# Order of the expert loads on the SyncE queue: gate, rows and up of one block, then down of the block before

## The chip, the cores and the metric

One core of a Trainium2 chip runs the whole kernel. The metric is the device time of one execution in microseconds (us); lower is better. Before the change three runs gave 1422.96, 1424.73 and 1426.99 us, so the median is 1424.73 us.

## What is computed

The kernel is one layer of three parts on 4 x 128 latent rows of width 512. The first two (cross attention over a context of 4 x 2048 rows, then a linear attention) are not touched. The third is a mixture of experts, and the change lies there:

```
shared = silu(flat @ sg) * (flat @ su) @ sd
probs = softmax(flat @ router_w)            # 8 experts
topk_p, topk_i = top_k(probs, 2)            # two experts for each token
topk_p = topk_p / (sum(topk_p) + 1e-09)
h  = silu(flat @ wg[e]) * (flat @ wu[e])    # for each expert e
eo = h @ wd[e]
out = shared + sum over e of cw[:, e] * eo  # cw holds topk_p
```

All data are 32-bit floats. The gate and up products are made with each operand split in a high and a low part (three matmuls instead of one), the down product with one matmul.

## The kernel before

The 512 tokens are sorted by expert into 15 blocks of 128 rows: block 0 to 7 belong to experts 1 to 8, and 7 spare blocks hold what does not fit (their expert is read at run time from the tile `owner`). GpSimd writes the tokens' rows into `row_scratch` in HBM (the scatter, eight indirect transfers, semaphore `scattered`), and SyncE reads a block's 128 x 512 rows back into a ring of three buffers (in the profile `row_room<-row_scratch`, 256 KB).

Each block needs three weight matrices of 512 x 512, 1024 KB each. Gate and up matrices are "units" (block j has unit 3 + 2j for gate, 4 + 2j for up). A unit lands in one of four raw buffers (unit number modulo 4). ScalarE copies its high part (`split_high`, L1582), VectorE subtracts to get the low part (`split_low`, L1647, semaphore `split_lo`), and then the raw buffer is free again. The raw buffers bear older names: `late_room` and `up_raw` hold gate matrices of even and odd blocks, `gate_raw` and `down_raw` hold up matrices of even and odd blocks. So `up_raw<-in_gate` is the gate load of an odd block. Down matrices go unsplit into a ring of three (`late_room`, `wo_room`, `wo_room`).

TensorE works in passes. In pass p it makes the gate product of block p (L1860, with transposes of block p-1's hidden rows between), then the up product of block p (L1874) with the transposes of the rows of block p+1 between, then the down product of block p-1 (L1894). Ahead of the up product it waits for the rows of block p+1:

```
pe.wait_ge(split_lo, v + 1)
if j + 1 < BLOCKS:
    pe.wait_ge(rows_landed[(j + 1) % 3], 16 * ((j + 1) // 3 + 1))
```

ScalarE splits the gate matrix of block p+1 at the start of pass p, and the up matrix of block p+1 after the rows of block p+1 have been turned, late in pass p. At a pass's end it copies the down result (L1628) and stores it to HBM (L1631, 256 KB).

SyncE issues all the loads in program order, and it waits where it stands. `load_unit` (L1514) waits until the unit four before it has been split. `load_rows` (L1524) waits until the rows three blocks before have been turned. `load_down(j)` (L1519) waits until the down product of block j-3 is made, which is the end of pass j-2. So the order in which these three are written sets both when a load may start and what stands before it.

Of the kernel before, what the change touches and what calls it, by code (L numbers as in the profile page):

```python
# [47 lines left out]
BLOCKS = EXPERTS + EXTRAS  # L48
LATE = 2
GATE, UP, DOWN = range(3)  # L50
# [1356 lines left out]
def experts(nc, d, keep):  # L1407
    with ExitStack() as ctx:
# [96 lines left out]
        def unit_of(j, w):  # L1505
            return 3 + 2 * j + w
# [3 lines left out]
        @block.sync  # L1510
        def _(sp):
            def load_unit(v, expert):
                sp.wait_ge(split_lo, v - 3)
                sp.dma_start(raw[v % 4], d[WEIGHTS[(v - 3) % 2]][expert]).then_inc(raw_landed[v % 4], 16)  # L1514

            def load_down(j, expert):
                if j >= 3:
                    sp.wait_ge(e_down_done, j - 2)
                sp.dma_start(down[j % 3], d["down"][expert]).then_inc(down_landed[j % 3], 16)  # L1519

            def load_rows(j):
                if j >= 3:
                    sp.wait_ge(rows_turned, j - 2)
                sp.dma_start(rows[:, j % 3, :], d["row_scratch"][j * P:(j + 1) * P, :]).then_inc(rows_landed[j % 3], 16)  # L1524

            expert_of = {j: j + 1 for j in range(EXPERTS)}

            def find_expert(j):
                if j >= EXPERTS:
                    s = j - EXPERTS  # L1530
                    expert_of[j] = sp.value_load(owner[0:1, s:s + 1], min_val=1, max_val=EXPERTS)

            load_unit(unit_of(0, UP), 1)
            load_unit(unit_of(1, GATE), 2)
            load_down(1, 2)
            load_unit(unit_of(1, UP), 2)
            load_unit(unit_of(2, GATE), 3)
            sp.wait_ge(scattered, 16 * 2 * BATCH)
            load_rows(0)
            load_rows(1)  # L1540
            sp.wait_ge(owner_ready, 1)
            for j in range(2, BLOCKS):
                if j > 2:
                    find_expert(j)
                    load_unit(unit_of(j, GATE), expert_of[j])
                load_unit(unit_of(j, UP), expert_of[j])
                load_rows(j)
                load_down(j, expert_of[j])
            for b in range(BATCH):
                sp.wait_ge(out_ready, b + 1)  # L1550
                sp.dma_start(d["out"][b], y[:, b, :]).then_inc(y_stored, 16)
            sp.wait_ge(y_stored, 16 * BATCH)
# [489 lines left out]
```

## Time and profile before

| | before |
|---|---|
| device time, median of 3 runs (lowest to highest) | 1424.73 us (1422.96 to 1426.99) |
| span of the profiled execution, first to last instruction | 1426.5 us (the page lists no other time of this execution) |
| TensorE busy | 1379.3 us (97%) |
| VectorE, ScalarE, GpSimd busy | 852.6, 795.9, 832.1 us |
| expert passes, 1274.0 to 1401.5 us: TensorE busy | 121.50 of 127.50 us |
| the same stretch: busy share of the DMA engines, rate | 0.88, 328 GB/s |
| mean granted TensorE clock | 0.993 of full |

Times in the profile are counted from the start of the span. The 97% is an average over the whole kernel; the change touches only the last seventh of it, so that stretch is to be read by itself. "DMA share" is how busy the 16 DMA engines were, and GB/s what they moved.

### The profile page before, as it was taken

To read this page: it belongs to the slowest core of one execution; us is meant where nothing else is said; L and a number is where in the kernel's file an instruction comes from. 1 tells how busy PE (TensorE), PEld (TensorE's weight loads), DVE (VectorE), ACT (ScalarE), POOL (GpSimd) and SP (SyncE) were. 2 spreads that over 40 slices of the span, in tenths; PEclk is the share of its full clock that TensorE was granted. 3 is DMA by queue.
4 is the path that set the end of the run, shared out by engine and by line. 5 is a ranking of instruction groups with operands and counts; after the bars stand their busy time and mean duration, and the time that the engine had idled before them with its cause. 6 is when DMAs were issued, how large, how long until landed. Compare 5 with 4: busy or idle time off the path is not lost. (4 is left out here: it accounts for less than half of the span.)

```text
span 1426.5 us, 23291 instructions
## 1 busy us (share of the span) xinstructions
PE 1379.3 (97%) x8758; PEld 1128.3 (79%) x8758; DVE 852.6 (60%) x1422; ACT 795.9 (56%) x1237; POOL 832.1 (58%) x721
## 2 busy tenths in 40 slices
PE   5899999999999999999999999999999998999998
PEld 3578888888888888888888888888888576866654
DVE  6355656566665556666556566556555666657554
ACT  3356656666656666566666566666556413346552
POOL 3267767777767777767777677777666443200002
PEclk9999999999999999999999999999999999899999
DMA  6567776666676676666676756667688435569984
GB/s 239 188 112 132 115 138 104 126 117 134 117 137 119 111 130 115 131 129 119 111 131 114 138 111 130 126 118 122 118 179 125 148 126 184 205 242 347 369 312 146
DMA packets 115230, 218.08 MB, mean 153 GB/s; under 512 B 13360, under 2 KB 49200, under 8 KB 108976
## 3 DMA queue, kind: packets, MB, share of 16 engines
q1 hardware_dynamic: 111968, 209.00, 65.6%
q0 software_dynamic: 1280, 4.20, 0.9%
q10 hardware_dynamic: 1872, 3.41, 0.6%
q8 instruction: 70, 1.15, 0.4%
q14 instruction: 40, 0.33, 0.1%
HBM read 132.67 MB, written 16.78 MB: 105 GB/s over the span
## 5 line engine op out<-in xcount | busy, mean ns | idle before, releaser
L608 POOL TENSOR_TENSOR p_parts<-probs,p_parts 128x512 fp32r<-128x512 f32 x256 | 340.6, 1349 | 248.3 <-ACT p_parts L666 248.3
L666 ACT ACTIVATE p_parts<-probs 128x512 fp32r<-128x512 f32 x256 | 147.7, 625 | 237.7 <-PE banks L976 237.6
L792 DVE TENSOR_TENSOR probs<-banks,probs 128x1024 f32<-128x1024 f32 x128 | 156.7, 1224 | 146.1 <-ACT probs L672 146.1
L696 ACT ACTIVATE probs<-probs 128x1024 f32<-128x1024 f32 x128 | 135.9, 1061 | 140.3 <-POOL probs L615 140.3
L928 PE MATMUL banks<-wv_hi,x_hi 128*128 128x512 f32 x512 | 207.3, 405 | 4.6 <-PEq L170 4.6
L929 PE MATMUL banks<-wv_lo,x_hi 128*128 128x512 f32 x512 | 201.9, 394 | 0.0
L943 PE MATMUL banks<-x_hi,wk_hi 128*128 128x512 f32 x512 | 201.8, 394 | 0.0
L930 PE MATMUL banks<-wv_hi,x_lo 128*128 128x512 f32 x512 | 200.7, 392 | 0.0
L945 PE MATMUL banks<-x_hi,wk_lo 128*128 128x512 f32 x512 | 199.7, 390 | 0.0
L944 PE MATMUL banks<-x_lo,wk_hi 128*128 128x512 f32 x512 | 199.4, 389 | 0.0
L972 PE MATMUL banks<-p_parts,v_hi 128*65 128x128 f32 x1024 | 191.8, 224 | 0.0
L976 PE MATMUL banks<-p_parts,v_hi 128*65 128x128 f32 x1024 | 191.1, 223 | 0.0
L974 PE MATMUL banks<-p_parts,v_lo 128*64 128x128 f32 x1024 | 191.0, 223 | 0.0
L615 POOL TENSOR_SCALAR probs<-probs 128x1024 f32<-128x1024 f32 x128 | 156.8, 1225 | 15.9 <-DVE probs L792 11.5
L912 PE MATMUL banks<-queries,keys 128*128 128x256 f32 x1024 | 149.2, 288 | 0.8 <-DMA keys<-wo_room 0.8
L974 PEld LDWEIGHTS banks<-p_parts,v_lo 128*64 128x64 f32 x1024 | 138.9, 136 | 11.8 <-issue 0.6
L972 PEld LDWEIGHTS banks<-p_parts,v_hi 128*65 128x65 f32 x1024 | 139.6, 136 | 5.3 <-issue 0.5
L976 PEld LDWEIGHTS banks<-p_parts,v_hi 128*65 128x65 f32 x1024 | 139.2, 136 | 0.0
L672 ACT ACTIVATE probs<-banks 128x1024 f32<-128x1024 f32 x128 | 128.8, 1006 | 4.6 <-PE banks L912 4.6
L912 PEld LDWEIGHTS banks<-queries,keys 128*128 128x128 f32 x1024 | 129.6, 189 | 1.6 <-DMA keys<-wo_room 1.5
L930 PEld LDWEIGHTS banks<-wv_hi,x_lo 128*128 128x128 f32 x512 | 96.6, 189 | 21.7
L928 PEld LDWEIGHTS banks<-wv_hi,x_hi 128*128 128x128 f32 x512 | 97.0, 189 | 19.8 <-issue 5.4
(296 smaller groups left out, 2683.6 us busy)
## 6 DMA issues: line engine op xcount, KB each, us to landing
queries<-q_scratch SPq DMA_DIRECT2D x256, 128.0 KB, 6.5
keys<-wo_room SPq DMA_DIRECT2D x128, 256.0 KB, 5.6
keys<-turned_odd SPq DMA_DIRECT2D x128, 256.0 KB, 5.6
row_room<-in_ctx SPq DMA_DIRECT2D x64, 256.0 KB, 6.4
wo_room<-in_down SPq DMA_DIRECT2D x10, 1024.0 KB, 7.9
late_room<-in_gate SPq DMA_DIRECT2D x8, 1024.0 KB, 8.7
gate_raw<-in_up SPq DMA_DIRECT2D x8, 1024.0 KB, 10.2
up_raw<-in_gate SPq DMA_DIRECT2D x7, 1024.0 KB, 7.9
```

The source lines that it names most:

```text
L608: nc.gpsimd.tensor_tensor(p_parts[:, 1, j, :], probs[:, pair % 2, j, :], p_parts[:, 0, j, :].bitcast(F32), ALU.subtract).then_inc(p_lo_rea ...
L615: nc.gpsimd.tensor_scalar(mine, mine, CLIP / SCALE, -CLIP / SCALE, ALU.min, ALU.max).then_inc(clipped, 1)
L912: mm = nc.tensor.matmul(ps_s[:, j, i], keys[:, slot, 2 * (pair % 2) + j, i * P:(i + 1) * P], queries[:, pair % QUERY_SLOTS, j], start=True ...
L928: nc.tensor.matmul(out, x_hi[:, buf, k, cols], wv_hi[:, k, heads], start=(k == 0), stop=False)
L929: nc.tensor.matmul(out, x_hi[:, buf, k, cols], wv_lo[:, k, heads], start=False, stop=False)
L930: mm = nc.tensor.matmul(out, x_lo[:, buf, k, cols], wv_hi[:, k, heads], start=False, stop=(k == KT - 1))
L943: nc.tensor.matmul(ps_k, wk_hi[:, k, cols], x_hi[:, buf, k, :], start=(k == 0), stop=False)
L944: nc.tensor.matmul(ps_k, wk_hi[:, k, cols], x_lo[:, buf, k, :], start=False, stop=False)
L945: mm = nc.tensor.matmul(ps_k, wk_lo[:, k, cols], x_hi[:, buf, k, :], start=False, stop=(k == KT - 1))
L972: nc.tensor.matmul(sums[:, j, :], v_hi[:, i, 2 * m + j, :], p_parts[:, 0, j, cols], start=(i == 0), stop=False)
L974: nc.tensor.matmul(sums[0:DHEAD, j, :], v_lo[:, i, 2 * m + j, :], p_parts[:, 0, j, cols], start=False, stop=False)
L976: mm = nc.tensor.matmul(sums[:, j, :], v_hi[:, i, 2 * m + j, :], p_parts[:, 1, j, cols], start=False, stop=(i == ROW_TILES - 1))
```

## The change

The first loads and the loop of SyncE are written in another order. No load is added or taken away, and no other engine's code is changed.

```diff
             load_unit(unit_of(0, UP), 1)
             load_unit(unit_of(1, GATE), 2)
-            load_down(1, 2)
             load_unit(unit_of(1, UP), 2)
             load_unit(unit_of(2, GATE), 3)
+            load_down(1, 2)
             sp.wait_ge(scattered, 16 * 2 * BATCH)
             load_rows(0)
             load_rows(1)
+            load_rows(2)
+            load_unit(unit_of(2, UP), 3)
             sp.wait_ge(owner_ready, 1)
-            for j in range(2, BLOCKS):
-                if j > 2:
+            for j in range(3, BLOCKS + 1):
+                if j < BLOCKS:
                     find_expert(j)
                     load_unit(unit_of(j, GATE), expert_of[j])
-                load_unit(unit_of(j, UP), expert_of[j])
-                load_rows(j)
-                load_down(j, expert_of[j])
+                    load_rows(j)
+                    load_unit(unit_of(j, UP), expert_of[j])
+                load_down(j - 1, expert_of[j - 1])
```

On the SyncE queue at the start of the experts, before the change (the first row is the up load of block 0, `row_room` are the rows of blocks 0, 1 and 2; square brackets name the semaphores that SyncE waits for ahead of the row):

```order
L1514 DMA gate_raw<-in_up 128x2048 [waits split_lo]
L1514 DMA up_raw<-in_gate 128x2048 [waits split_lo]
L1519 DMA wo_room<-in_down 128x2048
L1514 DMA down_raw<-in_up 128x2048 [waits split_lo]
L1514 DMA late_room<-in_gate 128x2048 [waits split_lo]
L1524 DMA row_room<-row_scratch 128x512 [waits scattered]
L1524 DMA row_room<-row_scratch 128x512
L1514 DMA gate_raw<-in_up 128x2048 [waits split_lo,owner_ready]
L1524 DMA row_room<-row_scratch 128x512
L1519 DMA wo_room<-in_down 128x2048
```

The same place in the changed kernel:

```order
L1514 DMA gate_raw<-in_up 128x2048 [waits split_lo]
L1514 DMA up_raw<-in_gate 128x2048 [waits split_lo]
L1514 DMA down_raw<-in_up 128x2048 [waits split_lo]
L1514 DMA late_room<-in_gate 128x2048 [waits split_lo]
L1519 DMA wo_room<-in_down 128x2048
L1524 DMA row_room<-row_scratch 128x512 [waits scattered]
L1524 DMA row_room<-row_scratch 128x512 x2
L1514 DMA gate_raw<-in_up 128x2048 [waits split_lo]
```

The down load of block 1 (`wo_room`) now stands behind the gate load of block 2 (`late_room`), right ahead of the wait for the scatter, and the down load of block 2 has left this place.

Further on, on the same queue and before the change, the loads from down of block 3 to down of block 4:

```order
L1519 DMA late_room<-in_down 128x2048 [waits e_down_done]
L1514 DMA late_room<-in_gate 128x2048 [waits split_lo]
L1514 DMA gate_raw<-in_up 128x2048 [waits split_lo]
L1524 DMA row_room<-row_scratch 128x512 [waits rows_turned]
L1519 DMA wo_room<-in_down 128x2048 [waits e_down_done]
```

In the changed kernel, from gate of block 4 to gate of block 5:

```order
L1514 DMA late_room<-in_gate 128x2048 [waits split_lo]
L1524 DMA row_room<-row_scratch 128x512 [waits rows_turned]
L1514 DMA gate_raw<-in_up 128x2048 [waits split_lo]
L1519 DMA late_room<-in_down 128x2048 [waits e_down_done]
L1514 DMA up_raw<-in_gate 128x2048 [waits split_lo]
```

Gate and rows of a block now stand ahead of the down load (with its wait for TensorE) that stood ahead of them, the rows stand ahead of the up load, and the down load is the last of its group.

## Rows read from the trace of the kernel before

**Rows 1.** The page: the span and the engines' busy time.
```profile
span 1426.5 us, 23291 instructions
```

**Rows 2.** Stretches by pass: us, busy PE, PEld, DVE, ACT, POOL, clock, DMA share, GB/s.
```profile
1283.80:1293.70 9.90, 9.90 (x42) 6.57 (x42) 6.02 (x5) 6.04 (x7) 0.00 (x0) 1.00 0.95 351
1293.70:1304.40 10.70, 10.04 (x41) 6.53 (x40) 10.42 (x19) 5.97 (x7) 0.00 (x0) 1.00 0.97 386
...
1355.40:1370.60 15.20, 11.66 (x41) 7.61 (x40) 5.95 (x5) 5.88 (x6) 0.00 (x0) 0.89 0.75 272
```

**Rows 3.** Timeline of ScalarE: the copy that starts at each pass's end.
```profile
1273.99 0.60 ACT L1628 ACTIVATE row_room<-ps_y 128x512 f32<-128x512 f32 x1 [1.04 <-PE ps_y L1894]
...
1283.83 0.60 ACT L1628 ACTIVATE row_room<-ps_y 128x512 f32<-128x512 f32 x1 [1.04 <-PE ps_y L1894]
...
1401.51 0.60 ACT L1628 ACTIVATE row_room<-ps_y 128x512 f32<-128x512 f32 x1 [1.04 <-PE ps_y L1894]
```

**Rows 4.** The chain that ended last, around the passes: start, us, what.
```profile
1285.51 11.83 DMA row_room<-row_scratch
...
1310.75 0.87 PE ps_y L1829 x8
```

**Rows 5.** Waits of TensorE from 1264 to 1402 us: total, times, longest.
```profile
PE ps_up L1782 <- DVE x_lo L1647: 3.5, 1, 3.5
PE ps_up L1782 <- DMA row_room<-row_scratch: 2.5, 3, 1.1
```

**Rows 6.** Timeline of TensorE: the first up matmul of a pass that waited.
```profile
1297.48 0.47 PE L1782 MATMUL ps_up<-x_hi,rt_hi 128*128 128x512 f32 x1 [0.66 <-DMA row_room<-row_scratch]
...
1362.10 0.47 PE L1782 MATMUL ps_up<-x_hi,rt_hi 128*128 128x512 f32 x1 [3.54 <-DVE x_lo L1647]
```

**Rows 7.** Timeline of SyncE's issues, in the passes: start, us of the issue.
```profile
1273.99 0.33 SPq L1519 DMA_DIRECT2D late_room<-in_down  x1
1274.36 0.43 SPq L1514 DMA_DIRECT2D late_room<-in_gate  x1
1275.30 0.33 SPq L1514 DMA_DIRECT2D gate_raw<-in_up  x1
1275.68 0.52 SPq L1524 DMA_DIRECT2D row_room<-row_scratch  x1
...
1347.77 1.54 SPq L1524 DMA_DIRECT2D row_room<-row_scratch  x1
```

**Rows 8.** DMA issues from 1346.5 to 1348 us: count, size, us to landing.
```profile
down_raw<-in_up SPq DMA_DIRECT2D x1, 1024.0 KB, 13.8
...
row_room<-row_scratch SPq DMA_DIRECT2D x1, 256.0 KB, 14.2
```

**Rows 9.** Timeline of VectorE: low parts of an up and a gate matrix.
```profile
1272.98 2.29 DVE L1647 TENSOR_TENSOR x_hi<-gate_raw,x_hi 128x2048 fp32r<-128x2048 f32 x1 [1.11 <-ACT x_hi L1582]
1277.02 2.29 DVE L1647 TENSOR_TENSOR x_lo<-up_raw,x_lo 128x2048 fp32r<-128x2048 f32 x1 [1.74 <-ACT x_lo L1582]
```

**Rows 10.** Stretches of 2 us, columns as in Rows 2.
```profile
1326.00:1328.00 2.00, 2.00 (x12) 1.56 (x11) 0.28 (x2) 1.90 (x1) 0.00 (x0) 1.00 0.89 202
...
1332.00:1334.00 2.00, 2.00 (x6) 0.94 (x5) 0.89 (x2) 1.72 (x1) 0.00 (x0) 1.00 1.01 427
```

**Rows 11.** DMA queues from 1239.0 to 1243.0 us: packets, MB, share.
```profile
q1 hardware_dynamic: 95, 0.78, 81.0%
```

**Rows 12.** DMA queues from 1243.4 to 1249.2 us: packets, MB, share.
```profile
q0 software_dynamic: 480, 1.57, 66.9%
```

**Rows 13.** Timeline of SyncE's issues at the start of the experts.
```profile
1238.75 0.33 SPq L1514 DMA_DIRECT2D late_room<-in_gate  x1
1249.24 0.80 SPq L1524 DMA_DIRECT2D row_room<-row_scratch  x2
```

**Rows 14.** DMA issues from 1249 to 1250 us: count, size, us to landing.
```profile
row_room<-row_scratch SPq DMA_DIRECT2D x2, 256.0 KB, 2.7
```

**Rows 15.** Timeline of TensorE: the rows of block 0 are turned.
```profile
1253.97 0.60 PE L1787 MATMUL ps_gate<-ident,row_room 128*128 128x128 f32 x4
```

## The prediction

> **What bounds the kernel now.** I read the page first for the span, 1426.5 us [rows 1], and then only the stretch in which the experts run, since no other engine's program and no load outside it changes. There I asked of each pass how long it is when nothing disturbs it, and what made the others longer.
>
> The stretches by pass show TensorE busy for the whole of an undisturbed pass, 9.90 of 9.90 us, and VectorE and ScalarE for some 6 us of it [rows 2]. The copy of the down result marks each pass's end: 1273.99, 1283.83, and twelve passes after the first mark 1401.51 [rows 3]. So an undisturbed pass takes 1283.83 - 1273.99 = 9.84 us, and twelve take 118.08. The twelve took 1401.51 - 1273.99 = 127.52 us. Of the 9.44 more, 0.87 is eight transposes that one pass has in addition [rows 4]. That leaves 8.57 us of delay in four passes.
>
> What is waited for: TensorE's list of waits names the rows three times, 2.5 us in all, and once the low part of a gate matrix, 3.5 us [rows 5]. I take the fourth for the rows as well. The up product that waited 3.54 us began at 1362.10 [rows 6]; the rows of that batch were issued at 1347.77 [rows 7] and landed 14.2 us later, at 1361.97 [rows 8], and the code waits for them right there. The low part that the list names belongs to the gate matrix of the next block, which this product doesn't use; it merely ended at about that time. The chain shows the plain case: rows issued at 1285.51, landed at 1297.34 [rows 4], up product at 1297.48 [rows 6]. The waits listed sum to 6.0 us, the delay to 8.57: in the pass with the long wait the granted clock is 0.89 on average [rows 2], so some matmuls behind that wait ran at the lower level, 1.2 of 2.4 GHz, and the busy time of the waiting passes is up (11.66 against 9.90).
>
> Why the rows come last: at a pass's end SyncE issues down, gate, up and rows at 1273.99, 1274.36, 1275.30 and 1275.68 [rows 7]. The rows are 256 KB behind three loads of 1024 KB, and they are the first of the four that TensorE needs. The need is 3.1 us into the pass after the next: 1297.48 - 0.66 = 1296.82 [rows 6] against a pass start at 1283.83 + 9.84 = 1293.67 [rows 3]. From the issue that is 9.84 + 3.1 - 1.7 = 11.2 us, and the rows took 11.83 and 14.2 us to land where TensorE waited. That is the margin that is missing.
>
> **The change, part by part.** No instruction is added; the same loads go out in another order.
>
> *Gate and rows ahead of the down load.* Gate of block p+3 now stands behind down of block p+1 and waits only for its raw buffer, that is for the split of gate p+1 in pass p. VectorE ends that split at 1277.02 + 2.29 = 1279.31 [rows 9], 5.3 us into the pass (which began at 1273.99). The rows follow at about 5.7 us. They are needed two passes and 3.1 us after that pass began: 19.68 + 3.1 - 5.7 = 17.1 us from issue to need, in place of 11.2, with one 1024 KB load ahead of them in place of three. The longest landing that the traces show, 14.2 us, fits. All four waits go: -8.57 us, the clock's loss with them. On the blocks whose expert is read from `owner`, SyncE does that reading while it would wait for the split anyhow, so I cost it at nothing; uncovered, it would make gate and rows leave later by as much, out of the margin below.
>
> *Up, then down.* Up of block p+3 still waits for the split of up p+1, which ends at 1272.98 + 2.29 = 1275.27, 1.3 us after a pass's end [rows 9], so it leaves when it did. VectorE begins on an up matrix at 1272.98, 1.0 us ahead of a pass's end [rows 9], and ScalarE's part stands ahead of that (I estimate it at the same 2 us): 19.68 - 3.0 - 1.3 = 15.4 us from issue to need, against 13.8 us for the slowest up load [rows 8]. Down leaves 1.7 us later than before and has more than two passes. Gate is begun on VectorE 3.0 us into a pass [rows 9], on ScalarE some 2.3 us earlier, so it has 19.68 + 0.7 - 5.3 = 15.1 us. What is late next, if anything, is up or gate: 1.3 us to spare on the slowest landing, and 15.1 - 11.8 = 3.3 us on one like that of rows 4.
>
> *DMA rate.* A block moves 3 x 1024 + 2 x 256 KB = 3.67 MB with its store of the down result; in 9.84 us that is 373 GB/s. Two rows bound what the engines can give: 427 GB/s over 2 us in the middle of a batch [rows 10], which needs 8.6 us for a block, and 351 GB/s at a share of 0.95 over a pass [rows 2], which needs 10.5 us. In between stands 386 GB/s over 10.7 us [rows 2], 9.5 us for a block. The low figures hold the start of each batch: 202 GB/s in the 2 us after a batch's first issues [rows 10]. Now loads are issued twice in each pass, mid-pass and at its end, so the queue should seldom run dry. I take 9.5 us, below 9.84: no cost. At the other end 0.6 us a pass would be lost, over twelve passes 7.9, less the margin of 3.3 us.
>
> The Trainium skill speaks against that ("DMA: Bandwidth & Descriptors", Specifications): it gives HBM some 358 GB/s for each core. By that a block would need 10.25 us and twelve passes would lose 4.9 us more than here. The trace's 386 GB/s over a whole pass is above it, so I don't put it in the sum.
>
> *The start.* Down of block 1 used to leave long before the scatter; now it goes out right behind gate of block 2, issued at 1238.75 [rows 13], while GpSimd scatters. From 1239.0 to 1243.0 only the SyncE queue moved anything, 0.78 MB [rows 11]; 1.57 MB of the scatter moved only after that [rows 12], and SyncE could issue the first rows at 1249.24 [rows 13]. Another 1024 KB ahead of the scatter is 2.5 us at 427 GB/s: first rows issued at 1251.7, landed 2.7 us later [rows 14] at 1254.4, where TensorE turned them at 1253.97 without a wait [rows 15]. Cost 0.4 us. Bounds: 0 if the two queues share, and 4 us if the second load goes as slowly as the first (6.6 us to landing) with nothing gained elsewhere. I take 0.4, since the rows show the scatter standing still and the slow part of a load is its start, which is not repeated back to back.
>
> The skill has the queues share ("DMA: Bandwidth & Descriptors", Queues, rings and completion order: each DMA engine goes round robin between the queues that have work). By that the cost is 0 in place of 0.4. The trace does not look like it in those 4 us.
>
> *Sum.* 1426.5 - 8.57 + 0.4 = 1418.3 us for the profiled execution, a gain of 8.2. That execution lies 1.8 us above the median, 1424.73. If all of the 1.8 is a longer delay in the passes, the new median is 1418.3; if none of it, 1416.5. I take 1417.4.
>
> **The rivals.**
>
> *The slow stretch comes again, on another load.* The pass with 5.36 us of the delay (15.20 against 9.84 [rows 2]) had a batch that was 2 to 4 us slower than the others. If the same happens when an up load is out, with 1.6 us to spare on the slowest case, TensorE waits for up. Then only the other three waits go: 8.57 - 5.36 = 3.2, less 0.4: 1424.73 - 2.8 = 1421.9 us. For it: three of the four waits are short, so most of the gain hangs on one event. Against: the new batches are smaller. Chance 0.14.
>
> *DMA bound, partly.* At 351 GB/s, the row of a pass with a DMA share of 0.95 [rows 2], the loss is 7.9 - 3.3 = 4.6 us, and the gain 8.2 - 4.6 = 3.6: 1421.1 us. Against: 386 GB/s in the pass that follows. The Trainium skill's 358 GB/s (same page and section) would lose 4.9 - 3.3 = 1.6 us and give 1419.0. Chance 0.12.
>
> *DMA bound, and slower than before.* Each group of issues could start slowly, as at 1326 us: 202 GB/s for 2 us costs (427 - 202) x 2 us = 0.45 MB, 1.05 us, and a second slow 2 us half that. Two such starts in each pass make 8.6 + 3.1 = 11.7 us a block, twelve passes lose 12 x 1.86 - 3.3 = 19 us, and the time is 1424.73 - 8.2 + 19 = 1435.5. It decides from (8.2 + 3.3) / 12 = 0.96 us over the pass on, 10.8 us a block. For it: issues do come in two groups. Against: if the queue runs dry twice in a pass it is not what bounds. Chance 0.04.
>
> *The start costs its 4 us.* Place: the wait for the scatter. 1424.73 - 8.57 + 4 = 1420.2. Chance 0.05.
>
> **How the numbers follow.** My forecast, all waits gone, has 0.65. I take 0.3% (4.3 us, about what tells a change of this kernel from none) as the bound: faster means below 1420.4. The forecast and the costly start lie below it, 0.70; the slow stretch and the partly bound case stand a little above it, and with their spread a fifth of them falls below, so faster 0.75, same 0.21, slower 0.04. Its own range is 1414.5 to 1419.5, from the two readings of the median and some spread of the runs. To reach the rival with the slow stretch and the partial ones I set 1414.0 to 1422.5.
>
> **What would show it.** Right: the up products wait for no rows; the twelve passes from the first copy to the last take about 119 us; `row_room` is issued near 5.7 us into a pass, before the down load; no stretch of the passes with a clock under 1. The scatter ends near 1251.7 and the first turn of rows stands some 0.4 us later behind a wait. Wrong: waits of the up or gate product for `split_lo`, a DMA share near 1 in every pass with passes over 10 us, or a scatter that ends after 1253.

## The result and the profile after

The changed kernel takes 1422.37 us (median of 22 runs, 1419.03 to 1425.95), the kernel before beside it 1424.82 us (22 runs, 1422.78 to 1431.22). The ratio is 0.9976 with a 95% interval of 0.9969 to 0.9983: 3.4 us faster, between 2.4 and 4.4. The two medians are 2.45 us apart; the gain is taken from the ratio, which has the interval. A run of 1763 us of one later kernel, and two runs of 1798 and 2803 us of the kernel before beside it, stand in no median and no ratio below. I had forecast 1417.4 us, 7.3 us faster. The sign is right and the size is not; the measured gain is under half of the forecast, though the time lies inside the range.

The page of the changed kernel, span and busy time of TensorE:

```profile
span 1421.7 us, 23291 instructions
PE 1379.5 (97%) x8758; PEld 1129.0 (79%) x8758; DVE 851.5 (60%) x1422; ACT 796.7 (56%) x1237; POOL 831.5 (58%) x721
```

TensorE's waits in the changed kernel from 1264 to 1397 us, the stretch of [rows 5] (total, times, longest):

```profile
PE ps_gate L1784 <- DVE rt_lo L1653: 1.4, 1, 1.4
```

Nothing waits for rows any more. The one wait listed stands ahead of the twelve passes. (Names of lines behind SyncE's block are 2 higher after the change: L1896 is the L1894 of before.)

ScalarE's timeline of the changed kernel, the copies of [rows 3]:

```profile
1277.42 0.60 ACT L1630 ACTIVATE row_room<-ps_y 128x512 f32<-128x512 f32 x1 [1.04 <-PE ps_y L1896]
...
1287.25 0.60 ACT L1630 ACTIVATE row_room<-ps_y 128x512 f32<-128x512 f32 x1 [1.04 <-PE ps_y L1896]
...
1396.71 0.60 ACT L1630 ACTIVATE row_room<-ps_y 128x512 f32<-128x512 f32 x1 [1.04 <-PE ps_y L1896]
```

The twelve passes take 1396.71 - 1277.42 = 119.29 us; before they took 127.52 [rows 3]. That is 8.2 us less, where 8.57 was forecast of them. Yet the span is only 1426.5 - 1421.7 = 4.8 us shorter. SyncE's timeline of the changed kernel shows why, with the first load of an expert block:

```profile
1221.66 0.35 SPq L1514 DMA_DIRECT2D gate_raw<-in_up  x1
```

In the profiled execution of before that load left at 1217.97, though the program ahead of it is the same. So 3.7 us of the 8.2 stand against a late start of the whole part. The rest agrees: from this load to the first copy 55.8 us (before 56.0), from the last copy to the end 25.0 in both.

Stretches of the changed kernel, columns as in [rows 2]: the pass with the eight further transposes, two passes one behind the other, five passes, and all twelve:

```profile
1306.90:1318.00 11.10, 10.98 (x49) 7.68 (x50) 7.77 (x6) 6.97 (x8) 0.00 (x0) 1.00 0.98 384
1347.60:1357.40 9.80, 9.80 (x41) 6.53 (x40) 5.92 (x5) 5.96 (x7) 0.00 (x0) 1.00 1.00 399
1357.40:1367.20 9.80, 9.80 (x41) 6.54 (x40) 5.92 (x5) 5.98 (x6) 0.00 (x0) 1.00 0.97 366
1327.90:1377.10 49.20, 49.20 (x202) 32.74 (x201) 29.82 (x21) 30.02 (x31) 0.00 (x0) 1.00 0.98 378
1277.40:1396.70 119.30, 119.16 (x489) 79.33 (x489) 76.05 (x63) 72.96 (x74) 0.00 (x0) 1.00 0.91 348
```

TensorE is busy 119.16 of 119.30 us at a granted clock of 1.00. The stretches that had clocks under 1 were behind the long waits and went with them.

SyncE's issues in the pass that began at 1277.42, in the changed kernel:

```profile
1278.73 0.33 SPq L1514 DMA_DIRECT2D gate_raw<-in_up  x1
1279.10 0.47 SPq L1519 DMA_DIRECT2D late_room<-in_down  x1
1282.77 0.33 SPq L1514 DMA_DIRECT2D up_raw<-in_gate  x1
1283.14 0.43 SPq L1524 DMA_DIRECT2D row_room<-row_scratch  x1
```

Up leaves 1.3 us and gate 5.35 us into the pass, the rows at 5.7 us, each as forecast. How long the loads were out, by the view of DMA issues of the changed kernel from 1277 to 1379 us (count, size, median us to landing):

```profile
gate_raw<-in_up SPq DMA_DIRECT2D x6, 1024.0 KB, 7.0
up_raw<-in_gate SPq DMA_DIRECT2D x5, 1024.0 KB, 7.7
row_room<-row_scratch SPq DMA_DIRECT2D x10, 256.0 KB, 8.0
```

The rows have 17.1 us from issue to need and use 8.0. In the kernel before, the same view from 1273 to 1384 us (the first two are up loads):

```profile
gate_raw<-in_up SPq DMA_DIRECT2D x6, 1024.0 KB, 11.1
down_raw<-in_up SPq DMA_DIRECT2D x5, 1024.0 KB, 11.4
...
row_room<-row_scratch SPq DMA_DIRECT2D x11, 256.0 KB, 11.1
```

The rows' median, 11.1, stood just under the 11.2 us that they had, so rows that took a little longer than most made a pass wait.

### The profile page after: what moved, and what is told of

It is laid out like the page before. It is cut to its first block and busy times, and to the rows that moved or that the text cites. A ratio compares the mean times of both kernels' runs of the same rounds, so it can differ in the third digit from the quotient of the medians.

```text
span 1421.7 us, 23291 instructions
## 1 busy us (share of the span) xinstructions
PE 1379.5 (97%) x8758; PEld 1129.0 (79%) x8758; DVE 851.5 (60%) x1422; ACT 796.7 (56%) x1237; POOL 831.5 (58%) x721
## 5 line engine op out<-in xcount | busy, mean ns | idle before, releaser
L608 POOL TENSOR_TENSOR p_parts<-probs,p_parts 128x512 fp32r<-128x512 f32 x256 | 340.2, 1348 | 249.1 <-ACT p_parts L666 249.1
```

The source lines that it names most:

```text
L608: nc.gpsimd.tensor_tensor(p_parts[:, 1, j, :], probs[:, pair % 2, j, :], p_parts[:, 0, j, :].bitcast(F32), ALU.subtract).then_inc(p_lo_rea ...
```

## The experiments

That the rows were no longer waited for was clear from this trace. Open were the size (why 3.4 us when the passes gave back 8.2) and which part of the edit acts. Two explanations stood against each other: the delay in the one trace of before was larger than usual, or the change costs something elsewhere that one pair of traces doesn't show, at the start or in the part ahead of the experts.

### The kernel before, profiled again

> The kernel before, unchanged, for a second trace and a null measurement. Theory A (the delay of the rows differs from execution to execution, and the 8.57 us of the first trace was a large case; the stretch ahead of the experts varies by itself): ratio 1.000 within 0.001; in this trace the twelve passes hold 1 to 6 us of delay, and the first expert load is issued anywhere from 1217 to 1223 us. Theory B (the passes always hold about 8.6 us of delay, and the changed program loses some 5 us ahead of the experts, where its first expert load came at 1221.66 us against 1217.97): delay 7.5 to 9.5 us, first expert load at 1218 plus or minus 0.7 us.

No edit. 1425.88 us, ratio 1.0005 (0.9991 to 1.0018). Its waits of TensorE from 1265 to 1400 us:

```profile
PE ps_up L1782 <- DMA row_room<-row_scratch: 4.0, 4, 1.5
PE ps_gate L1782 <- DVE rt_lo L1651: 1.4, 1, 1.4
```

The rows make TensorE wait four times here too, but no wait is over 1.5 us, where one was 3.5 in [rows 5]. The twelve passes take 124.64 us: 5.3 us of delay over the 119.3 of the changed kernel, not 8.2. So the first trace was not typical, and more were wanted.

### Rows ahead of up, nothing else

```diff
-                load_unit(unit_of(j, UP), expert_of[j])
                 load_rows(j)
+                load_unit(unit_of(j, UP), expert_of[j])
                 load_down(j, expert_of[j])
```

> The old order, only with the rows ahead of the up load (down, gate, rows, up). The rows leave some 0.5 us earlier and have 1024 KB less ahead of them, about 2.5 to 3 us of landing. Theory A: delays of about 1 us go, a large one of 5 us loses 3; 0 to 1.5 us of delay left in the passes, ratio 0.9975 to 0.999. Theory B: any program that differs from the one before has its first expert load near 1221.7 us; passes 6 us faster, total 1 to 2 us faster. If instead the split of the gate matrix had been what the passes waited for, nothing changes: ratio 1.000 and the delays stay.

1422.14 us (10 runs), ratio 0.9972 (0.9962 to 0.9983): the whole gain from one swap in the kernel before. Its SyncE issues at a pass's end:

```profile
1276.40 0.33 SPq L1519 DMA_DIRECT2D late_room<-in_down  x1
1276.77 0.43 SPq L1514 DMA_DIRECT2D late_room<-in_gate  x1
1277.25 0.43 SPq L1524 DMA_DIRECT2D row_room<-row_scratch  x1
1277.72 0.66 SPq L1514 DMA_DIRECT2D gate_raw<-in_up  x1
```

The four loads still leave together, but the rows have two large ones ahead of them in place of three. Its DMA issues from 1277 to 1392 us:

```profile
row_room<-row_scratch SPq DMA_DIRECT2D x11, 256.0 KB, 10.1
down_raw<-in_up SPq DMA_DIRECT2D x5, 1024.0 KB, 11.6
```

And its waits of TensorE from 1264 to 1396 us:

```profile
PE ps_gate L1782 <- DVE rt_lo L1651: 1.4, 1, 1.4
```

The rows leave 1277.25 - 1276.40 = 0.85 us into the pass, where they left 1.7 us into it before [rows 7], and take 10.1 us in place of 11.1: some 1.8 us earlier in all. That was enough: the twelve passes take 119.29 us. Only the rows and the up load changed places, and the up load, now the later of the two, is not waited for; so the delay of the passes, all of it, was the rows.

### The loop without the start

The changed kernel with the down load of block 1 back in its old place (rows and up of block 2 stay ahead of the wait for the owners):

```diff
+            load_down(1, 2)
             load_unit(unit_of(1, UP), 2)
             load_unit(unit_of(2, GATE), 3)
-            load_down(1, 2)
             sp.wait_ge(scattered, 16 * 2 * BATCH)
```

> The changed kernel with the down load of block 1 back in its old place ahead of the up load of block 1, so without the added load beside the scatter. Both theories: no delay in the passes. The scatter ends some 31.2 us after the first expert load in place of 33.0. Since in the changed kernel the first rows landed 0.1 us ahead of TensorE's turn, it costs nothing there: ratio to the kernel before the same as the changed kernel's, 0.9976 within 0.001. If the added load costs time in other executions, this one is 0.3 to 1 us faster than that.

1421.81 us, ratio 0.9971 (0.9959 to 0.9982); passes 119.32 us. SyncE is past the scatter 30.7 us after the first expert load, where the changed kernel needs 1254.66 - 1221.66 = 33.0. The intervals of the two overlap almost wholly: the later scatter costs nothing that can be measured.

### Down last, rows behind up

The changed kernel with the old order of rows and up:

```diff
-                    load_rows(j)
                     load_unit(unit_of(j, UP), expert_of[j])
+                    load_rows(j)
                 load_down(j - 1, expert_of[j - 1])
```

> The changed kernel with rows behind up again (gate, up, rows, down of the block before): the rows leave about 1.7 us after a pass's end as in the kernel before, but with only an up load and what is left of a gate load ahead of them. Theory A and B: no delay in the passes, as in the changed kernel, since rows should land 7 us after their issue and have 11.2. If the place of the rows in the group is what counts, delays of about 1 us come back. Ratio 0.9965 to 0.9985.

1422.76 us (11 runs), ratio 0.9977 (0.9967 to 0.9987); passes 119.29 us. Its DMA issues from 1277 to 1392 us:

```profile
row_room<-row_scratch SPq DMA_DIRECT2D x11, 256.0 KB, 7.4
```

So either half of the loop's edit removes the delay alone, and together they give no more than one.

### The start without the loop

The first loads as in the changed kernel, the loop in its old order:

```diff
             sp.wait_ge(owner_ready, 1)
-            for j in range(3, BLOCKS + 1):
-                if j < BLOCKS:
-                    find_expert(j)
-                    load_unit(unit_of(j, GATE), expert_of[j])
-                    load_rows(j)
-                    load_unit(unit_of(j, UP), expert_of[j])
-                load_down(j - 1, expert_of[j - 1])
+            load_down(2, expert_of[2])
+            for j in range(3, BLOCKS):
+                find_expert(j)
+                load_unit(unit_of(j, GATE), expert_of[j])
+                load_unit(unit_of(j, UP), expert_of[j])
+                load_rows(j)
+                load_down(j, expert_of[j])
```

> Only the start of the change: down of block 1 behind gate of block 2, rows and up of block 2 ahead of the wait for the owners; the loop in the old order (gate, up, rows, down). Five traces of the kernel before hold 3.2 to 8.2 us of delay in the passes (mean 5.5) and have the first expert load at 1215.8 to 1220.8 us (mean 1218.3); five of kernels without delay have it at 1219.6 to 1221.7 (mean 1220.7). Theory A (that 2.4 us is chance): delay of 3 to 8 us as in the kernel before, ratio 1.000 within 0.001. Theory C (a program other than the one before has the stretch ahead of the experts some 2 us longer): the same delay, ratio 1.0010 to 1.0020, first expert load at 1220 to 1222 us. Both: the scatter ends about 33.0 us after the first expert load, in place of 31, and block 0 starts no later for it.

1426.33 us, ratio 1.000 (0.9985 to 1.0016). SyncE's first rows in it:

```profile
1251.23 1.28 SPq L1524 DMA_DIRECT2D row_room<-row_scratch  x3
```

That is 32.65 us after its first expert load (1218.58), and still the way from that load to the end of the first pass is 55.7 us, as in the other kernels. The start neither costs nor gains; the delay of the passes is there again, 3.2 us. Its first expert load is early although the program is a changed one, which speaks, as one trace, against the idea that a changed program makes the part ahead of the experts longer.

### More executions of the kernel before, one of the kernel after

No edit in any of these; each is one traced execution. The table numbers those of the kernel before from 1 to 10, in this order.

> The kernel before once more, for its trace alone: how much delay do the twelve passes of an ordinary execution hold? The two traces so far hold 8.2 and 5.3 us over the 119.3 us that all four kernels without waits show, yet the four are only 3 to 4 us faster in the medians. Theory A (the two traces were large draws): delay of 1 to 5 us here, first expert load between 1218 and 1223 us. Theory C (the delay is always 5 to 8.5 us, and in the kernel before something ahead of the experts is faster by some 2 to 4 us than in the changed ones): delay 5 to 8.5 us, first expert load at 1218 to 1219.5 us.

> As the look before it. Theory A: delay 1 to 5 us, first expert load between 1218 and 1223 us. Theory C: delay 5 to 8.5 us, first expert load at 1218 to 1219.5 us.

> As the two looks before it. Theory A: delay 1 to 5 us, first expert load between 1218 and 1223 us; the three differ among themselves by over 1 us. Theory C: delay 5 to 8.5 us, first expert load at 1218 to 1219.5 us.

> The changed kernel once more, for its trace alone, beside the three looks at the kernel before. Both theories: twelve passes in 119.3 us. Theory A: first expert load anywhere between 1217 and 1223 us, as in the kernel before. Theory C: 1220 to 1222 us.

> The kernel before, for its trace. Theory A: first expert load on average at 1220 to 1221 us over this look and the two beside it, delay in the passes 2 to 5 us. Theory C: first expert load on average at 1218.3 us, delay 5 us.

> The kernel before, for its trace, as the look before it. Theory A: the mean of the first expert load over the three looks is 1220 to 1221 us. Theory C: it is 1218.3 us.

> The kernel before, for its trace, as the two looks before it. Theory A: the mean of the first expert load over the three looks is 1220 to 1221 us. Theory C: it is 1218.3 us.

> The kernel before, for its trace, one of four. If the early first load was chance: mean first expert load of the four at 1220.2 us or later, mean delay still 4 to 6 us, so mean spans of 1424 us or more. If it is not chance: mean first expert load at 1218.7 us, mean delay 5.3 us.

> The kernel before, for its trace, second of four. If the early first load was chance: mean first expert load of the four at 1220.2 us or later; if not: 1218.7 us. The delay decides a third case: a mean of 3.5 us or less would mean that the first eight held too much of it.

> The kernel before, for its trace, third of four. Same expectations on the mean of the four: first expert load at 1220.2 us (chance) or 1218.7 us (not), delay of 5.3 us (as in the first eight) or 3.5 us (as the spans would have it).

> The kernel before, for its trace, last of four. Same expectations on the mean of the four: first expert load at 1220.2 us (chance) or 1218.7 us (not), delay of 5.3 us (as in the first eight) or 3.5 us (as the spans would have it).

All traces of the kernel before. "Twelve passes" is worked out as in [rows 3], the delay is what they take over 119.3 us, and the waits are TensorE's for the rows:

| trace of before | span | first expert load | twelve passes | delay | waits for rows |
|---|---|---|---|---|---|
| ahead of the prediction | 1426.5 | 1217.97 | 127.52 | 8.2 | 6.0 |
| profiled again | 1424.6 | 1219.27 | 124.64 | 5.3 | 4.0 |
| trace 1 | 1421.8 | 1217.55 | 123.55 | 4.25 | 3.0 |
| trace 2 | 1419.3 | 1215.78 | 122.50 | 3.2 | 2.4 |
| trace 3 | 1427.5 | 1220.76 | 126.01 | 6.7 | 4.2 |
| trace 4 | 1422.0 | 1217.75 | 123.62 | 4.3 | 3.6 |
| trace 5 | 1427.0 | 1221.06 | 124.59 | 5.3 | 4.4 |
| trace 6 | 1424.6 | 1219.70 | 124.22 | 4.9 | 4.0 |
| trace 7 | 1425.2 | 1220.60 | 123.96 | 4.7 | 4.1 |
| trace 8 | 1424.3 | 1221.04 | 122.62 | 3.3 | 2.6 |
| trace 9 | 1425.2 | 1222.00 | 122.56 | 3.3 | 2.2 |
| trace 10 | 1420.9 | 1217.77 | 122.44 | 3.1 | 2.2 |

The further trace of the kernel after had a span of 1419.6 us, its first expert load at 1219.58, and twelve passes of 119.34 us.

The delay is 3.1 to 8.2 us, with a mean of 4.7 (standard error 0.44) and a median of 4.5. The trace from which I forecast is the largest of the twelve. The smallest, trace 10, by its copies:

```profile
1273.51 0.60 ACT L1628 ACTIVATE row_room<-ps_y 128x512 f32<-128x512 f32 x1 [1.04 <-PE ps_y L1894]
...
1395.95 0.60 ACT L1628 ACTIVATE row_room<-ps_y 128x512 f32<-128x512 f32 x1 [1.04 <-PE ps_y L1894]
```

A pass that loses over 3 us, as the one of 15.20 us in [rows 2], occurred in one other trace only, trace 3. Its stretch of that pass, columns as in [rows 2]:

```profile
1359.00:1372.60 13.60, 11.68 (x41) 7.63 (x41) 5.97 (x5) 5.88 (x6) 0.00 (x0) 0.87 0.78 293
```

It is the same pass, with the same signs: granted clock 0.87, DMA share 0.78, TensorE's busy time up to 11.68. In the list of waits of trace 3 it appears as a wait for rows of 1.9 us at most:

```profile
PE ps_up L1782 <- DMA row_room<-row_scratch: 4.2, 4, 1.9
```

So the event is real and comes now and then; why its batch of loads is slow, no run shows. I had taken it as a fixed part of every execution.

A third explanation was formed on the way. In the first eight traces the first expert load of before was often earlier than in the kernels without delay, so the program itself might end the earlier part later once it is changed (theory C). Traces 7 to 10 have 1220.35 us on average, where 54 executions of kernels without delay have 1220.2 (their span less the 200.0 us that follow). With the start-only kernel's 1218.6 the 2 us of that theory are not borne out. All twelve traces have 1219.3 on average, 0.9 us earlier than the kernels without delay; whether that is chance, these runs don't settle.

## Why the prediction was right in kind and wrong in size

**What bounds the passes: right.** TensorE waited for the rows, the last of four loads issued together. Putting only the rows ahead of up removes every wait. The 3.54 us that the list puts down to VectorE [rows 5, 6] were the rows too. By the code the up product waits for two things, its own up matrix to be split and the rows. VectorE's timeline of the kernel before has the split of that up matrix:

```profile
1354.40 2.29 DVE L1647 TENSOR_TENSOR x_hi<-gate_raw,x_hi 128x2048 fp32r<-128x2048 f32 x1 [1.10 <-ACT x_hi L1582]
```

It ended at 1356.69, over 5 us before the product began at 1362.10; the rows landed at 1361.97. In trace 3, the one with the same slow pass, every listed wait of the up products is for rows.

**All four waits go, the clock's loss with them: right, and a small wait came up behind them.** The passes are 119.29 us; about 119 was forecast. The clock is 1.00 throughout. The 0.4 us between 8.57 and 8.2 are in the pass with the eight further transposes. It takes 11.13 us from copy to copy in the changed kernel (11.12 to 11.17 in the five traces without delay), but 10.70 to 10.74 in ten of the twelve traces of before. The transposes themselves cost 0.87 in both, by the prediction's line of the chain and by TensorE's timeline of the changed kernel (1313.54 to 1314.41 us). What is new is that the gate product at the head of that pass begins later, right behind the low part of its rows. VectorE and TensorE in the changed kernel, then the same two in the kernel before:

```profile
1306.29 0.68 DVE L1653 TENSOR_TENSOR rt_lo<-ps_gate,rt_hi 128x512 fp32r<-128x512 f32 x1
1307.02 0.50 PE L1784 MATMUL ps_gate<-x_lo,rt_hi 128*128 128x512 f32 x1
...
1302.86 0.68 DVE L1651 TENSOR_TENSOR rt_lo<-ps_gate,rt_hi 128x512 fp32r<-128x512 f32 x1
1303.79 0.79 PE L1782 MATMUL ps_gate<-x_lo,rt_hi 128*128 128x512 f32 x1
```

After the change the product starts 0.05 us behind the end of `rt_lo` and 0.10 us behind the pass's mark (1306.92); before, 0.25 us behind `rt_lo` and 0.60 ahead of the mark (1304.39). VectorE has 19 instructions in the pass ahead, where most have 5, and is busy 9.52 of its 9.80 us:

```profile
1297.10:1306.90 9.80, 9.78 (x40) 6.17 (x38) 9.52 (x19) 5.99 (x6) 0.00 (x0) 1.00 0.90 341
```

While TensorE waited for rows in that pass, VectorE caught up unseen. The prediction looked for what is late next among up and gate; it was the low part of the rows, in one pass. That this lateness makes the whole 0.43 us fits these lines; no run tests it.

**The failed step is the sizing of the delay.** "That leaves 8.57 us of delay in four passes" was true of that execution, and the sum carried it over to the median whole or nearly so. Twelve traces have 4.7 on average. More than half of what I counted in that execution, 5.36 us, hung on a single pass, which loses more than 3 us in two traces of twelve. I had seen that ("most of the gain hangs on one event") and used it for a rival about where the slow stretch would fall next, instead of asking how often it occurs.

**The comparison with the median hid it.** "That execution lies 1.8 us above the median" set a span, 1426.5, against a median of device times. In the executions of the kernel before that have both numbers the device time stands 1.7 to 2.9 us above the span, so this one lay at least 1426.5 + 1.7 - 1424.73 = 3.5 us above the median. And its first expert load, at 1217.97, came 1.3 us ahead of the mean of the twelve, 1219.3: the long delay was partly offset by an early start. An execution 3.5 us too long that starts 1.3 us early has some 4.8 us too much in its passes, and 8.2 less 4.8 is 3.4 us. That this meets the measured 3.4 is partly luck: the 3.5 is a lower bound, and the twelve traces put the excess of the first at 8.2 - 4.7 = 3.5 us. From one trace the early start could not be seen; that span and device time differ could have been.

**The start: its price too high, its mechanism not as forecast.** Down of block 1 ahead of the scatter makes SyncE pass it later. In the fourteen traces with the load in its old place SyncE issues the first rows 30.4 to 31.3 us after the first expert load, 30.8 on average (1249.24 - 1217.97 = 31.3 in the first [rows 13]); in the four with the new place it is 32.65 to 33.0, on average 32.9. So it costs the scatter some 2.1 us, where 2.5 was forecast.

The forecast let the whole second load go ahead of the scatter. In the changed kernel from 1242.5 to 1247.0 us, with both loads and four indirect issues out, the queue view does show only SyncE's queue (packets, MB, share):

```profile
q1 hardware_dynamic: 142, 1.10, 75.5%
...
row_scratch<-x_norm,pos POOLq DMA_INDIRECT x4, 8.1
```

But this standstill ends where it ended before: 1247.0 is 25.3 us after the first expert load, and in the kernel before the scatter moved again between 1243.0 and 1243.4, which is 25.0 to 25.4 us after it [rows 11, 12]. A second load did not make it longer. From 1247.0 to 1250.7 us the two queues then moved side by side:

```profile
q1 hardware_dynamic: 128, 0.93, 72.6%
q0 software_dynamic: 112, 0.39, 26.0%
```

From 1250.7 to 1254.6 us the scatter had the engines nearly to itself:

```profile
q0 software_dynamic: 368, 1.18, 74.6%
q1 hardware_dynamic: 18, 0.07, 4.1%
```

So the second load slowed the scatter by sharing with it. The Trainium skill has the queues share by turns ("DMA: Bandwidth & Descriptors", Queues, rings and completion order). The trace agrees from 1247.0 us on, with 128 packets of one queue beside 112 of the other; the standstill ahead of that it does not explain, nor does any run here.

The rows of block 0 were issued at 1254.66 and took 2.6 us, by the view of DMA issues from 1254.5 to 1255:

```profile
row_room<-row_scratch SPq DMA_DIRECT2D x1, 256.0 KB, 2.6
```

They landed at 1257.26. TensorE turned them then, without a wait, by its timeline of the changed kernel:

```profile
1257.37 0.60 PE L1789 MATMUL ps_gate<-ident,row_room 128*128 128x128 f32 x4
```

The 0.4 us forecast became 0 because TensorE had slack: in the first trace the rows landed at 1251.94 and were turned at 1253.97 [rows 13 to 15], 2.0 us later. In the changed kernel 0.1 us of it is left, so a scatter that ends later still has next to no slack to use.

**The DMA rate: right.** A block needs 373 GB/s and five passes in a row moved 378 at a share of 0.98, with TensorE busy all the time. By the 358 GB/s of the Trainium skill ("DMA: Bandwidth & Descriptors", Specifications) a pass would take 10.25 us, as an estimate; they are 9.83, so the measured rate decides. That the share reaches 1.00 in a pass shows how little is left there: with a faster TensorE part I'd expect the DMA to be the next limit, which no run here tests.

**The rivals.** None happened. Two of them, the slow stretch on another load (1421.9) and the partly bound DMA (1421.1), gave times near the measured 1422.37, for reasons that the trace of after excludes: no load is waited for, and no pass is over 9.84 us but the one with the transposes. That the gain is already smaller in an ordinary execution was the rival I lacked.

**What stays open.** The mean delay of 4.7 us (3.8 to 5.6, two standard errors) against a measured gain of 3.4 (2.4 to 4.4) leaves about 1 us. In the twelve traces the first expert load is on average 0.9 us earlier than in the kernels without delay, which is about this rest. Traces 7 to 10 make it look like scatter. Against that, the 59 executions of the kernel before that stand beside the experiments and have a span on record have 1423.8 us on average; less 200.0 and the mean delay of 4.7, that would put their first load at 1219.1, as early as in the traces. It stays open.

A version that beats the changed kernel didn't come out: the rows-ahead swap and the loop alone are the same within their intervals, and of the twelve passes only the one with the transposes is longer than its own work, by 0.43 us.

## What to carry to other kernels

When several loads leave in one burst on one queue, issue them in the order of need: here the last one, 256 KB, took about as long to land as the 1024 KB load ahead of it (11.1 us beside 11.1 and 11.4), and one place forward, 1.8 us, was all that was wanted. When a wait goes, look at which engine used that wait to catch up. A delay that hangs on one long wait is priced from several executions, or the forecast says how often such a wait may occur. Before a profiled execution is set against a median, bring both to the same kind of time, and see whether the part ahead of the change is early or late in it.

## What the runs showed of the hardware that was not expected

The same program, with nothing changed ahead of that point, issues its first expert load anywhere from 1215.8 to 1222.0 us, 6 us apart, while the stretch behind the passes is 24.9 to 25.0 us in every trace. A single pair of traces thus can't show a gain of 3 us in the span; the stretch in question, measured for itself, shows it at once.

The queue of the indirect scatter (q0) stood still for some 4 us in both kernels, from 1239.0 to 1243.0 us before and from 1242.5 to 1247.0 after, while 1024 KB loads of SyncE's queue were out. The two transfers that GpSimd had issued by then had already moved, by the queue view of the kernel before from 1234.0 to 1238.7 us:

```profile
q0 software_dynamic: 160, 0.52, 29.5%
```

The third to sixth, issued from 1236.84 to 1243.35 us, came only behind the standstill. One load out or two made no difference to when it ended. Whether the loads hold it or something on the way of the third transfer, no run shows.
